# Batches of 424 nodes, table tiles of 128 by 512 and split row stores in a graph network kernel

## What was changed

BN, the nodes of a batch, goes from 400 to 424, with four edge tiles as before and new window starts; the batches go from 125 to 118. The table stage goes from 100 tiles of 4 x 125 nodes to 98 of 4 x 128. Tables in HBM are padded to 98 x 512 rows. A row tile of a batch now has 106 partitions in place of 100, and its stores and loads are split into two DMAs, of 96 and of 10 partitions. The stores of the mask tables, which have as many partitions as there are batches, are split at partition 112. In the attention stage the mask load of a group of four batches is issued four batches later in the loop of the issuing engine. VectorE's walks leave one turn of the loop to the unrolled tail (short=1). The general path keeps edge tiles of 125.

```diff
 SLOTS = 128
 K = 4
-BN = 400
-BATCHES = N // BN
+BN = 424
+BATCHES = -(-N // BN)
 NBLK = BATCHES * K
 WIN = 128
-FROM = (0, 88, 184, 272)
+FROM = (0, 92, 204, 296)
 CT = 4
 CP = BN // CT
+PARTS = ((0, 96), (96, CP))
 BS = K * SLOTS
 UNROLL = 6
 AHEAD = 16
 Q = 4
 GROUPS = -(-BATCHES // Q)
 LANES = Q * K * H
-TP, TT = 125, 4
+TP, TT = 128, 4
 TN = TP * TT
-TILES = N // TN
+TILES = -(-N // TN)
+NP = TILES * TN
+assert NP >= BATCHES * BN
 LAYERS = 3
 EPS = 1e-5
 BIG = 1e30
 GP = BATCHES
+TABLE_PARTS = ((0, 112), (112, GP))
 GG = K
-EC = E // TP
+EP = 125
+EC = E // EP
...
-def walk(eng, body, count, lag, reach=2, pause=None, meanwhile=None, unroll=UNROLL):
+def walk(eng, body, count, lag, reach=2, pause=None, meanwhile=None, unroll=UNROLL, short=0):
...
     first = -(-(lag + reach) // unroll)
     for off in range(first * unroll):
         body(At(0, off, count, unroll))
-    turns = count // unroll
+    turns = count // unroll - short
     for start, end in ((first, turns),) if pause is None else ((first, pause), (pause, turns)):
         if start == pause:
             meanwhile()
         with eng.Fori(start, end) as turn:
             for off in range(unroll):
                 body(At(turn, off, count, unroll))
-    for off in range(count % unroll + lag):
+    for off in range(count - turns * unroll + lag):
         body(At(0, turns * unroll + off, count, unroll))
...
-        hs_table = dram("hs_table", [N, D])
-        attT = dram("attT", [D, N])
-        resid_rows = dram("resid_rows", [N, D])
-        xT_l = [dram(f"xT_{l}", [D, N]) for l in range(LAYERS)]
-        y_table = [dram(f"y_table_{l}", [N, D]) for l in range(LAYERS)]
+        hs_table = dram("hs_table", [NP, D])
+        attT = dram("attT", [D, NP])
+        resid_rows = dram("resid_rows", [NP, D])
+        xT_l = [dram(f"xT_{l}", [D, NP]) for l in range(LAYERS)]
+        y_table = [dram(f"y_table_{l}", [NP, D]) for l in range(LAYERS)]
         masks_d = dram("masks_d", [NBLK, 4, SLOTS])
         dloc_d = dram("dloc_d", [NBLK, SLOTS])
...
         def tables_sync(sp):
             sp.wait_ge(tables_ready, 1)
-            sp.dma_start(masks_d.rearrange("(p g) m s -> p (g m s)", g=GG), masks[:].rearrange("p g m s -> p (g m s)")).then_inc(tables_out, 16)
-            sp.dma_start(dloc_d.rearrange("(p g) s -> p (g s)", g=GG), dloc_r[:].rearrange("p g s -> p (g s)")).then_inc(tables_out, 16)
-            sp.wait_ge(tables_out, 32)
+            for lo, hi in TABLE_PARTS:
+                sp.dma_start(masks_d.rearrange("(p g) m s -> p (g m s)", g=GG)[lo:hi, :],
+                             masks[lo:hi, :, :, :].rearrange("p g m s -> p (g m s)")).then_inc(tables_out, 16)
+                sp.dma_start(dloc_d.rearrange("(p g) s -> p (g s)", g=GG)[lo:hi, :],
+                             dloc_r[lo:hi, :, :].rearrange("p g s -> p (g s)")).then_inc(tables_out, 16)
+            sp.wait_ge(tables_out, 16 * 2 * len(TABLE_PARTS))
             sp.wait_ge(const_in, ALL_CONSTS)
...
-                if i.opens(Q):
-                    s = i.slot(2 * Q) // Q
-                    held = min(Q, BATCHES - i.n()) * K if i.fixed else Q * K
-                    wait(sp, q_seg_sum, i.use(Q, -1))
+                late = i.back(4)
+                if late.opens(Q):
+                    s = late.slot(2 * Q) // Q
+                    held = min(Q, BATCHES - late.n()) * K if late.fixed else Q * K
+                    wait(sp, q_seg_sum, late.use(Q, -1))
                     sp.dma_start(fmask_b[0:held * H, s, :, :].rearrange("p m s -> p (m s)"),
-                                 masks_d[bass.ds(i.n(0, K), held), :, :].rearrange("k m s -> k (m s)").unsqueeze(1)
+                                 masks_d[bass.ds(late.n(0, K), held), :, :].rearrange("k m s -> k (m s)").unsqueeze(1)
                                  .broadcast_to([held, H, 4 * SLOTS])).then_inc(h_mask_in[s], 16)
                 b, d = i.back(15), i.back(17)
...
                     sp.wait_ge(h_yev, d.n(1))
-                    sp.dma_start(node_rows(y_table[0], d), fy_b[:, d.slot(4), :, :]).then_inc(h_y_out[d.slot(4)], 16)
+                    for lo, hi in PARTS:
+                        sp.dma_start(node_rows(y_table[0], d)[lo:hi, :, :], fy_b[lo:hi, d.slot(4), :, :]).then_inc(h_y_out[d.slot(4)], 16)
                     sp.wait_ge(h_res, d.n(1))
-                    sp.dma_start(node_rows(resid_rows, d), fres_b[:, d.slot(4), :, :]).then_inc(h_res_out[d.slot(4)], 16)
+                    for lo, hi in PARTS:
+                        sp.dma_start(node_rows(resid_rows, d)[lo:hi, :, :], fres_b[lo:hi, d.slot(4), :, :]).then_inc(h_res_out[d.slot(4)], 16)
             walk(sp, body, BATCHES, 17, reach=4, unroll=AHEAD)
             for s in range(4):
-                for o in (h_x1_out, h_y_out, h_res_out):
-                    sp.wait_ge(o[s], 16 * len(range(s, BATCHES, 4)))
+                for o, stores in ((h_x1_out, 1), (h_y_out, len(PARTS)), (h_res_out, len(PARTS))):
+                    sp.wait_ge(o[s], 16 * stores * len(range(s, BATCHES, 4)))
...
-                    wait(dve, h_res_out[d.slot(4)], d.use(4) * 16)
+                    wait(dve, h_res_out[d.slot(4)], d.use(4) * 16 * len(PARTS))
                     v.tensor_tensor(fres_b[:, d.slot(4), :, :], row_p[0:CP, :].rearrange("p (c d) -> p c d", d=D),
...
-            walk(dve, body, BATCHES, 13, reach=4, unroll=AHEAD)
+            walk(dve, body, BATCHES, 13, reach=4, unroll=AHEAD, short=1)
...
                 j = i.back(3)
                 if last_layer and j.live():
                     wait(sp, f_sum, j.n(-2))
-                    sp.dma_start(x1_b[:, j.slot(3), :, :], block_rows(resid_rows, j)).then_inc(g_x1[j.slot(3)], 16)
+                    for lo, hi in PARTS:
+                        sp.dma_start(x1_b[lo:hi, j.slot(3), :, :], block_rows(resid_rows, j)[lo:hi, :, :]).then_inc(g_x1[j.slot(3)], 16)
                 k = i.back(lag)
                 if k.live():
                     if not last_layer:
                         sp.wait_ge(g_xnew, k.n(base + 1))
                         sp.dma_start(xT_l[l + 1][:, bass.ds(k.n(0, BN), BN)], xnew_b[:, k.slot(UNROLL), :]).then_inc(cols_out[k.slot(UNROLL)], 16)
                     sp.wait_ge(g_yev, k.n(base + 1))
-                    sp.dma_start(block_rows(out if last_layer else y_table[l + 1], k), yrow_b[:, k.slot(UNROLL), :, :]
-                                 ).then_inc(g_yo[k.slot(UNROLL)], 16)
+                    for lo, hi in PARTS:
+                        sp.dma_start(block_rows(out if last_layer else y_table[l + 1], k)[lo:hi, :, :], yrow_b[lo:hi, k.slot(UNROLL), :, :]
+                                     ).then_inc(g_yo[k.slot(UNROLL)], 16)
             walk(sp, body, BATCHES, lag)
             for s in range(UNROLL):
-                sp.wait_ge(g_yo[s], 16 * uses(UNROLL, l + 1)[s])
+                sp.wait_ge(g_yo[s], 16 * len(PARTS) * uses(UNROLL, l + 1)[s])
...
-                    gather(pool, i, y_table[l], g_idx, rows_in, g_pre, l * BATCHES)
+                    gather(pool, i, y_table[l][0:N, :], g_idx, rows_in, g_pre, l * BATCHES)
...
-            walk(dve, body, BATCHES, 6 if last_layer else 3, reach=UNROLL - 1)
+            walk(dve, body, BATCHES, 6 if last_layer else 3, reach=UNROLL - 1, short=1)
...
+    x = np.concatenate([a["x"], np.zeros([NP - N, D], np.float32)])
     psi, phi = a["L1_gnn_psi_w"], a["L1_gnn_phi_w"]
     arrays = {
-        "xT": a["x"].T, "x": a["x"],
+        "xT": x.T, "x": x,
...
-    args.append(nc.dram_tensor("out_x", [N, D], FP32, kind="ExternalOutput").ap())
+    args.append(nc.dram_tensor("out_x", [NP, D], FP32, kind="ExternalOutput").ap())
     gnn_kernel(nc, *args)
-    return run_bass_kernel_spmd(nc, [given], core_ids=[0]).results[0]["out_x"]
+    return run_bass_kernel_spmd(nc, [given], core_ids=[0]).results[0]["out_x"][:N]
```

More of the change, by code:

```diff
@@ L500, in gnn_kernel @@
         o_sh = sb("o_sh", [TP, 1, TT])
[L501 to L522, removed]
-        e_last = sb("e_last", [H, 1])
-        e_shift = sb("e_shift", [TP, H])
@@ L525, in gnn_kernel @@
[L525 to L530, removed]
+        e_src = sb("e_src", [EP, 1], I32)
+        e_ints = sb("e_ints", [EP, 3], I32)
+        e_row_i = sb("e_row_i", [EP, 2, EP], I32)
+        e_cols = sb("e_cols", [EP, 3])
+        e_row = sb("e_row", [EP, 2, EP])
+        e_more = sb("e_more", [EP, 1])
@@ new lines, in gnn_kernel @@
+        e_put_f = sb("e_put_f", [EP, 1])
+        e_put = sb("e_put", [EP, 1], I32)
+        is_last = sb("is_last", [EP, 1])
+        same = sb("same", [EP, EP])
+        carry_on = sb("carry_on", [EP, EP])
+        src_rows = sb("src_rows", [EP, D])
+        dst_rows = sb("dst_rows", [EP, D])
+        max_rows = sb("max_rows", [EP, H])
+        e_pre = sb("e_pre", [EP, D])
+        e_leaky = sb("e_leaky", [EP, D])
+        e_prod = sb("e_prod", [EP, D])
+        e_score = sb("e_score", [EP, H])
@@ L534, in gnn_kernel @@
+        e_keep = sb("e_keep", [H, EP])
+        e_pen = sb("e_pen", [H, EP])
```

(61 more changed lines are left out.)

## The program it belongs to

```python
def gnn0(x, edge_index, W_src, W_dst, attn, W_out, b_out, gamma, beta):
    h_src = (x @ W_src).reshape(N, H, D)
    h_dst = (x @ W_dst).reshape(N, H, D)
    h_src_e = h_src[src]
    s = einsum('ehd,hd->eh', leaky_relu(h_src_e + h_dst[dst], 0.2), attn)
    m = segment_max(s, dst, N)
    exp = jnp.exp(s - m[dst])
    alpha = exp / (segment_sum(exp, dst, N)[dst] + 1e-08)
    out = segment_sum((h_src_e * alpha[..., None]).reshape(-1, H * D), dst, N)
    out = out @ W_out + b_out + x
    return layernorm(out) * gamma + beta

def gnn1(x, edge_index, psi_w, psi_b, phi_w, phi_b, dp_w, dp_b):
    for l in range(3):
        m = relu(concatenate([x[dst], x[src]]) @ psi_w[l] + psi_b[l])
        agg = segment_sum(m, dst, N) / maximum(degree, 1)
        x = relu(concatenate([x, agg]) @ phi_w[l] + phi_b[l]) + x
    return x @ dp_w + dp_b

x = layernorm(x + gnn0(x, ...))
x = layernorm(x + gnn1(x, ...))
```

## Where the time went without the edit

| | |
|---|---|
| time, median of 3 runs | 3380.68 us (3373.27 to 3386.21) |
| profiled execution, own time | 3367.01 us |
| its span in the trace | 3365.2 us |
| PE (TensorE matmul) busy | 3062.3 us, 91% |
| DVE (VectorE) busy | 2405.2 us, 71% |
| ACT (ScalarE) busy | 1795.0 us, 53% |
| POOL (GpSimd) busy | 2014.8 us, 60% |
| mean granted TensorE clock | 0.937 of full speed |
| DMA | 660.03 MB, mean 196 GB/s |

### One profiled run, no edit

The page is one execution under the profiler, slowest core; times in us unless marked ns, Lnnn a source line. Parts: engine busy times, 40 slices in busy tenths (PEclk is TensorE's granted clock), DMA queues, the critical chain, the costliest instruction groups (busy, mean ns, idle before and its releaser), DMA issues.

```text
span 3365.2 us, 74835 instructions
## 1 busy us (share of the span) xinstructions
PE 3062.3 (91%) x20161; PEld 2577.8 (77%) x20161; DVE 2405.2 (71%) x6311; ACT 1795.0 (53%) x3665; POOL 2014.8 (60%) x2013
## 2 busy tenths in 40 slices
PE   5665799999999999799999998999999899999998
PEld 4554577777777777688888887888888788888886
DVE  7000698888888888566666665666666589999998
ACT  1111477777777777344444443444444356666666
POOL 0000776555555540477777776777777677777775
PEclk6555799999999999899999999999999999999999
DMA  5554566655656554588878776777887778887776
GB/s 162 172 171 151 158 181 180 192 164 174 189 153 194 170 168 131 164 224 225 225 222 225 222 217 189 224 222 224 226 222 225 195 202 225 222 216 216 217 214 174
DMA packets 643913, 660.03 MB, mean 196 GB/s; under 512 B 65318, under 2 KB 543335, under 8 KB 643645
## 3 DMA queue, kind: packets, MB, share of 16 engines
q1 hardware_dynamic: 579034, 526.45, 52.1%
q0 software_dynamic: 64736, 132.11, 17.5%
HBM read 426.61 MB, written 231.68 MB: 196 GB/s over the span
## 4 chain that ended last, share of the span: by engine, by line
POOL 42%; PE 19%; issue 18%; SPq 9%; DMA 6%; DVE 4%; ACT 1%; POOLq 1%; DVEq 0%; ACTq 0%
POOL rows_b L1385 41%; SPq L453 6%; PE bank L995 3%; DMA resid_rows<-fres_b 3%; PE bank L1001 2%; PE bank L1005 2%; PE bank L1011 2%; PE bank L986 2%; PE bank L1026 2%; PE bank L975 2%; PE bank L980 2%; PE bank L976 2%; SPq L457 1%; PE bank L1022 1%; POOL frows_b L957 1%
## 5 line engine op out<-in xcount | busy, mean ns | idle before, releaser
L1385 POOL DMA_INDIRECT rows_b<-y_table,idx_b x1500 | 1468.0, 979 | 618.9 <-issue 448.1
L957 POOL DMA_INDIRECT frows_b<-hs_table,fidx_b x500 | 539.4, 1079 | 669.8 <-DVE fidx_b L1097 293.9
L1591 DVE TENSOR_TENSOR pre_b<-bank,rows_b 128x512 f32<-128x512 f32 x375 | 257.7, 687 | 331.2 <-issue 237.4
L1488 PE MATMUL bank<-z_b,to_slot 128*128 128x128 f32 x3000 | 411.9, 281 | 57.5 <-DVE pre_b L1591 56.5
L1480 PE MATMUL bank<-psi_dst_s,xt_b 128*128 128x128 f32 x3000 | 404.7, 279 | 32.7 <-DMA xt_b<-xT 15.3
L1488 PEld LDWEIGHTS bank<-z_b,to_slot 128*128 128x128 f32 x3000 | 367.2, 193 | 75.8 <-issue 65.1
L1585 DVE TENSOR_SCALAR to_node<-iota_row,dloc_c,invdeg_c 128x128 f32<-128x128 f32 x1500 | 422.6, 366 | 0.0
L1541 ACT COPY agg_b<-bank 128x400 f32<-128x400 f32 x375 | 181.8, 485 | 420.6 <-PE bank L1496 420.6
L1496 PE MATMUL bank<-to_node,m_b 128*128 128x128 f32 x3000 | 397.7, 276 | 3.4 <-ACT m_b L1549 3.4
L1480 PEld LDWEIGHTS bank<-psi_dst_s,xt_b 128*128 128x128 f32 x3000 | 371.9, 195 | 35.0 <-issue 29.2
L1549 ACT ACTIVATE m_b<-pre_b 128x512 f32<-128x512 f32 x375 | 235.2, 627 | 299.4 <-DVE pre_b L1591 297.8
(11 more groups left out here) (158 smaller groups left out, 5213.6 us busy)
## 6 DMA issues: line engine op xcount, KB each, us to landing
dl_b<-dloc_d SPq DMA_DIRECT2D x375, 256.0 KB
xt_b<-xT SPq DMA_DIRECT2D x375, 200.0 KB
xT<-xnew_b SPq DMA_DIRECT2D x250, 200.0 KB
y_table<-yrow_b SPq DMA_DIRECT2D x250, 200.0 KB
fdl_b<-dloc_d SPq DMA_DIRECT2D x125, 256.0 KB, 5.2
xt_in<-in_xT SPq DMA_DIRECT2D x100, 250.0 KB, 6.3
hs_table<-hs_out SPq DMA_DIRECT2D x100, 250.0 KB
fx_b<-in_xT SPq DMA_DIRECT2D x125, 200.0 KB, 5.8
```

The source lines that it names most:

```text
L957: nc.gpsimd.indirect_dma_start(frows_b[:, i.slot(AHEAD), k, :], None, hs_table, bass.IndirectOffsetOnAxis(ap=fidx_b[:, i.slot(AHEAD), k:k ...
L1385: nc.gpsimd.indirect_dma_start(rows_b[:, i.slot(UNROLL), k, :], None, table, bass.IndirectOffsetOnAxis(ap=idx_b[:, i.slot(UNROLL), k:k + 1 ...
L1488: last = nc.tensor.matmul(wide[1][:, b * D:(b + 1) * D], to_slot[:, j.slot(2), b * SLOTS:(b + 1) * SLOTS], z_b[:, j.slot(2), b * D:(b + 1) ...
L1591: v.tensor_tensor(pre_b[:, j.slot(2), :], wide[1][:, 0:K * D], rows_b[:, j.slot(UNROLL), :, :].rearrange("p k d -> p (k d)"), ALU.add).the ...
```

## Expected

The prediction took TensorE to lead in the layers and attention stage, and suspected the store loading few DMA engines in the table stage. Savings of 72 + 32 + 50 = 154 us took 3381 to 3227 us, range 3150 to 3295.

## On the chip

The kernel now needs 9.3% less time.

The changed kernel takes 3069.33 us (median of 4 runs, 3062.93 to 3072.86) against 3383.44 us before (3373.27 to 3390.25): the ratio is 0.907, 95% interval 0.904 to 0.910. That is 314 us saved, twice the 154 that were forecast, and outside the range. The profiled execution's span went from 3365.2 to 3068.2 us, 297 us less.

A forecast was written before the change was run, and what follows sets the result against it.

The forecast's parts named there:

- 72 in the layers: Layers: TensorE leads, a batch grows from 5.08 to about 5.18 us, 375 batches become 354, 72 us saved.
- 32 in the attention stage: Attention stage: 27 us saved by fewer, larger batches and perhaps 5 by the later mask load.
- 50 in the table stage: Table stage: 50 us taken as the saving, between 95 us and 6 us.
- the two cases: Table stage: 128 partitions spread evenly over the DMA engines, 95 us saved; or not, two tiles, 6 us.
- the floor: Table stage: a tile could fall from 3.02 us to no less than TensorE's 2.1 us, at half clock.
- batch term: Attention stage: TensorE leads, a batch goes from about 8.0 to 8.25 us, 27 us saved over about 1000.
- queue term: Attention stage: the later mask load stops holding up the other loads, perhaps 5 us saved.
- The way to a slower kernel: A batch of 424 nodes overflows its four tiles or windows; general path, above 10000 us; slower given 0.04.

## Looking back

### Why the prediction was wrong: right on the batch, too small on the stores and the queue

The 314 us saved have three main causes, each measured by a run that differs in that one thing. Fewer and larger batches are worth 136 us: with batches of 400 and all else as in the changed kernel, that much of the gain was missing. Splitting the table stage's store of h_src, which then keeps more of the DMA engines busy, is worth 110 us, measured with that store alone split at partition 112. Moving the mask load of the attention stage behind the stores that were ready is worth 50 us, measured with that alone. The split of the other row moves earned little by itself (8 us), but the batch of 424 stands on it: with these moves in one piece the changed kernel took 4945 us.

The forecast of 154 us (72 in the layers, 32 in the attention stage, 50 in the table stage) failed in two terms: the table stage, put at 50 us, saved 130, and the late mask load, put at 5, saved 48 alone. By spans 297 us were saved, 143 more than forecast, and these two are 123 of the 143.

**The table stage: half of the right mechanism, and a wrong floor.** The prediction suspected that a store of 125 partitions loads few DMA engines, put the saving at 95 us if true and 6 if not, and took 50. It was true: cutting the store at partition 112 and changing nothing else brought a tile from 2.98 to 1.85 us and the DMA engines' share from 0.58 to 1.01, and the kernel to 3265 us. The Trainium skill, DMA: Bandwidth & Descriptors, section Why a DMA increments its semaphore by 16 and not by 1, gives a transfer as many engines as the largest number up to 16 that divides the slowest dimension at both its ends; that would be 5 for 125 partitions, 16 for 112 and 128, 2 for 106. The runs fit it, though no trace here counts a transfer's engines: 256,000 bytes in 2.98 us are 86 GB/s or 17 for each of 5, in the first two layers of the kernel with whole moves of 106 partitions 217,088 bytes in 7.2 us are 30 GB/s or 15 for each of 2, and the 297 GB/s of the table stage after the change are 19 for each of 16. Hedging between the two cases cost 45 us of the sum. The step that failed outright is the floor: 2.1 us a tile, which is TensorE's busy time at the granted clock of 0.50. The prediction took that clock as fixed, and it was not. With the store out of the way the granted clock was 0.98, the eight matmuls of a tile took 1.15 us in place of 2.06, and the stage ran at 1.79 us a tile, now at a DMA share of 1.00. The stores of the edge tables behind the last tile, waited for 12.7 us before and 3.6 after, were not in the sum at all.

**The attention stage: batch term right, queue term a tenth of what it was.** The forecast for fewer and larger batches was 27 us, from a TensorE that leads and matmuls that grow with the batch, 0.25 us for each; the same kernel with 400 and with 424 nodes a batch differed by 31 us there, at 7.35 and 7.55 us a batch. That TensorE leads is what the chain of work that ended last says, 95% matmuls after the change; no run took work from TensorE in this stage. The late mask load was put at 5 us; alone it measured 48 us in this stage. The number that tells it was in the trace of the kernel before: the queue of SyncE stood 273.7 us of 600 at the mask load, up to 19 us at a time, and ACT and VectorE waited 70.8 us of these 600 for stores that were late behind it. TensorE's 189 busy of 200 us hid this, since the gaps come in a burst once a group of four batches. After the change TensorE was busy 198 of 200 us in the middle of the stage.

**The layers: nearly the right sum from the wrong engine.** The prediction had TensorE lead at 293 of 300 us busy, let a batch grow from 5.08 to 5.18 us, and so saved 72 us; 85 were measured. TensorE was not the limit, and the trace of the kernel before had it: the chain of work that ended last, in 100 us of the first layer, was 74.7% gathers and 25.0% the steps between them. With a matmul of 0.88 us a batch left out the first two layers stayed at 5.09 and 5.11 us, and between 400 and 424 nodes a batch went from 5.07 and 5.08 us to 5.06 and 5.11. The gathers, which the prediction saw at nearly that pace, set it: four a batch, each 0.97 us and 0.30 us to the next, 5.08 us with 400 nodes as with 424. So seven of 125 batches are worth 7/125 x 1981 = 111 us, and 112 were measured between the kernels with 400 and 424 nodes. The rest is a loss that was not in the sum: with batches of 400 and all else changed the layers were 28 us longer than before, nearly all in the last one, where gathers went from 1.00 to 1.05 us. The split moves alone had made the layers 26 us longer; a run that left the layers unchanged had them 10 us longer, so the size is uncertain by about that. The longer gathers are mostly those beside one VectorE instruction, the one that builds the one-hot matrix to_slot: with batches of 400 and all else changed, 102 gathers of the last layer took over 1.2 us against 42 before, and 91 of the 102 overlapped it. So a shift in time between VectorE and the gathers is the likelier reason than more transfers in the queues. No run tried either alone, and it stays open.

**The way to a slower kernel** that the prediction named, a batch that overflows its edge tiles, did not come: the batched stages ran as before, with 118 batches in place of 125.

### What to carry to other kernels

Look at the partition count of every store and load before the engines: if no number near 16 divides it, as with the 125 and 106 of these runs, half-idle DMA engines and held issues may come from that transfer, and a cut at a multiple of 16 (112 and 96 here) costs a few lines. Put a load that waits for a buffer behind the stores that are ready, not in front of them, and read the waits of the issuing queue as closely as those of the engines. When two engines both look full, read the chain of work that ended last, and compare the pace with the sum of one engine's own durations and steps; the engine whose sum gives the pace within a few hundredths of a us, at every size, is the one to count by.

### What was not expected of the hardware

A busy share of TensorE of 0.95, and of 0.98 before, did not mean that it set the pace of the layers: with 0.88 us of matmul a batch left out its share fell to 0.84, and the same 222 gathers ran in 300 us. The granted TensorE clock in the table stage rose from 0.50 (1.2 GHz) to 0.98 (close to 2.4 GHz throughout) when the store was split, though TensorE's busy share was 0.69 before and 0.65 with the split. And with moves of 106 partitions in one piece a batch of the first two layers took 7.2 us, where moves of 100 in one piece had not kept it from a pace of 5.05: the changed kernel was 61% longer with them than with the same moves split (4945 against 3069 us).
